# An order of its own for the last pairs of an attention and feed-forward kernel

## The diff under test

Steps 0 to 29 stay. From pair 30 on the loop is replaced by a written-out list for each engine. Pair 31's scores and V product come ahead of pair 29's up product. For pairs 29 to 31 the butterflies on g are no longer done: `cond2_turned` sums over the four blocks of x1 in PSUM with the weights or their negative, which GpSimd makes, so that the second condition gives g after both stages. For pair 31 the second transform is one float32 matmul per half on the squares (no high and low parts), the first two butterfly stages and the quantising go by halves of the blocks, and the last down product, the addition and the store by halves of the columns; pair 31's feed-forward uses banks 0 and 1. The number of bare matmuls falls, and they go to another bank.

```diff
+            def cond2_turned(c):
+                pe.wait_ge(d_x1, c + 1)
+                pe.wait_ge(p_neg, c - TAIL + 2)
+                dst, w = cond_out(ps67), (w2_in[:, c % 2, :], neg_w2(c))
+                for n in range(KC):
+                    for e in range(2):
+                        r = slice(e * T, e * T + T)
+                        for f in range(2):
+                            for m in range(KC):
+                                sign = ((m & n) ^ ((m & n) >> 1)) & 1
+                                x0 = m * P + f * T
+                                mm = pe.matmul(dst[f * T:f * T + T, e, n, :], x1_of(c)[r, x0:x0 + T], w[sign][r, :],
+                                               start=(m == 0), stop=(m == KC - 1))
+                mm.then_inc(s_g, 1)
...
+            def hadamard2_whole(half):
+                pe.wait_ge(a_sq, 2 * LAST + half + 1)
+                pe.matmul(bank[half], had, sq[:, 4 * half:4 * half + 4, :].rearrange("p a b -> p (a b)"),
+                          start=True, stop=True).then_inc(s_f2, 1)
...
+            def last_down():
+                pe.wait_ge(d_out, LAST)
+                for blocks in range(2):
+                    pe.wait_ge(d_q2t, NPAIR + blocks)
+                    for half in range(2):
+                        for k in range(4 * blocks, 4 * blocks + 4):
+                            mm = pe.matmul(bank[2 + half][:, 0:D // 2], q2T[:, k, :], down_w[:, k, half * (D // 2):(half + 1) * (D // 2)],
+                                           start=(k == 0), stop=(k == FC - 1))
+                        if blocks == 1:
+                            mm.then_inc(s_down, 1)
...
-            for c in range(N_STEP):
-                if pair(c):
-                    scores(c)
+            for c in range(TAIL):
+                scores(c)
...
+            # TensorE
+            scores(30)
+            up(28, 0)
+            up(28, 1)
+            o_product(29)
+            hadamard2(28, 0)
+            hadamard2(28, 1)
+            v_product(30)
+            turn_p(30, 0)
+            cond2_turned(29)
+            turn_p(30, 1)
+            turn_max(28)
+            hadamard1(29)
+            spread_scale(28)
+            scores(31)
+            v_product(31)
+            turn_q1(29)
+            pv(30)
+            up(29, 0)
+            up(29, 1)
+            down(27)
+            o_product(30)
+            hadamard2(29, 0)
+            hadamard2(29, 1)
+            cond2_turned(30)
+            down(28)
+            hadamard1(30)
+            turn_p(31, 0)
+            turn_max(29)
+            turn_p(31, 1)
+            spread_scale(29)
+            turn_q1(30)
+            pv(31)
+            up(30, 0)
+            up(30, 1)
+            o_product(31)
+            hadamard2(30, 0)
+            hadamard2(30, 1)
+            cond2_turned(31)
+            down(29)
+            hadamard1(31)
+            turn_max(30)
+            keep_clock(8, up_w[:, 0, :], bank[7])
+            turn_q1(31)
+            keep_clock(2, up_w[:, 0, :], bank[7])
+            up(31, 0)
+            spread_scale(30)
+            up(31, 1)
+            hadamard2_whole(0)
+            hadamard2_whole(1)
+            down(30)
+            keep_clock(14, up_w[:, 0, :], bank[7])
+            turn_max(31)
+            keep_clock(4, up_w[:, 0, :], bank[7])
+            spread_scale(31)
+            keep_clock(6, up_w[:, 0, :], bank[7])
+            last_down()
...
+            # ScalarE, from pair 31's exponentials on
+            exp(31, 0)
+            exp(31, 1)
+            copy_v(31)
+            copy_o(30)
+            squares(29)
...
+            # VectorE, between pair 29's first transform and pair 30's residual
+            apply_scale2(28)
+            add_alibi(31, 0)
+            add_alibi(31, 1)
+            round1(29)
+            row_max(31, 0)
+            row_max(31, 1)
+            copy_q1t(29)
+            less_max(31, 0)
+            less_max(31, 1)
+            split_o(30)
+            round2(28)
+            add_out(27)
+            clip2(28)
+            exp_sum(31, 0)
+            exp_sum(31, 1)
...
+            # VectorE, the end
+            fly0(31, 0)
+            last_fly1(0)
+            fly0(31, 1)
+            last_fly1(1)
+            last_fly2()
+            col_max(31)
+            add_out(30)
+            max2(31)
+            limit2(31)
+            invert2(31)
+            scale2(31)
+            back2(31)
+            last_quantised(0)
+            last_quantised(1)
+            last_out(0)
+            last_out(1)
```

More of the change, by code:

```diff
@@ L147, in adaln_attn_ffn @@
         s_stored = [sem(f"s_stored_{i}") for i in range(2)]
+        p_neg = sem("p_neg")
         s_h = sem("s_h")
@@ L222, in adaln_attn_ffn @@
         LAST_JOB = 4 * (NPAIR - 2)
+        LAST = NPAIR - 1
+        TAIL = NPAIR - 2
         def pair(p):
@@ L245, in adaln_attn_ffn, with x1_of, ffn_banks, f2_out @@
         pv_out = ps67[:, :].rearrange("p (b n) -> p b n", b=2)[:, :, 0:2 * P].rearrange("p b (a t) -> p b a t", a=KC // 2)
+        def x1_of(c):
+            if c == TAIL - 1:
+                return h_sum[:, 0].rearrange("p a b -> p (a b)")
+            return (x1 if c < TAIL else x_res)[:, c % 2, :]
+        def ffn_banks(f):
+            return ps01 if f == LAST else ps45
+        def f2_out(f):
+            return ffn_banks(f)[:, :].rearrange("p (m t) -> p m t", m=FC)
+        def neg_w2(c):
+            return x_in[:, c % 2, 0:T]
         def by_bank(t):
@@ L337, in _ @@
                     load_cond1(c + 6, c + 5)
-                if pair(c - 3):
+                if c - 3 == LAST:
+                    for half in range(2):
+                        n = slice(half * (D // 2), (half + 1) * (D // 2))
+                        sp.wait_ge(d_out, NPAIR + half)
+                        sp.dma_start(out[bass.ds(LAST * P, P), n], out_sb[:, LAST % 2, n]).then_inc(s_stored[LAST % 2], 16)
+                elif pair(c - 3):
                     sp.wait_ge(d_out, c - 2)
@@ L345, in _ @@
             sp.wait_ge(s_stored[0], 16 * (NPAIR // 2))
[L346 removed]
+            sp.wait_ge(s_stored[1], 16 * (NPAIR // 2 + 1))
         @block.tensor
@@ L381, in scores @@
             def scores(c):
+                if c > 0:
+                    pe.wait_ge(a_pt, 2 * c)
                 pe.wait_ge(a_qk, N_JOBS + 8 * (c // 2))
@@ L415, in v_product @@
                     pe.wait_ge(s_wlo, 3)
-                else:
+                elif c < LAST:
                     pe.wait_ge(d_x1, c)
@@ L462, in o_product @@
                 pe.wait_ge(d_olo, c + 1)
-                if next_group(c):
+                if c < TAIL:
                     pe.wait_ge(a_qk, jobs_done(c, 3))
@@ L524, in down @@
                 pe.wait_ge(d_q2t, f + 1)
-                if next_group(f + 2):
+                if f < TAIL - 3:
                     pe.wait_ge(a_qk, jobs_done(f + 2, 2))
-                elif pair(f + 2):
-                    pe.wait_ge(a_v, f + 3)
-                elif pair(f + 1):
+                elif f == TAIL - 3:
+                    pe.wait_ge(a_v, NPAIR)
+                elif f == TAIL - 2:
+                    pe.wait_ge(a_v, NPAIR - 1)
+                else:
                     pe.wait_ge(d_x1, f + 2)
-                else:
-                    pe.wait_ge(d_out, f - 1)
                 for k in range(FC):
@@ L598, in _ @@
                     hadamard2(c - 2, 1)
-                if next_group(c) and c != 1:
+                if c != 1:
                     qk(c, 0)
@@ L604, in _ @@
                     cond2(c - 1)
-                if pair(c) and c > 0:
+                if c > 0:
                     v_product(c)
@@ L608, in _ @@
                     next_cond1(c)
-                if next_group(c):
-                    qk(c, 1)
+                qk(c, 1)
                 if c == 1:
                     w_total(1)
-                if c == NPAIR:
-                    keep_clock(12, up_w[:, 0, :])
                 if pair(c - 1):
                     hadamard1(c - 1)
-                if c == NPAIR + 1:
-                    keep_clock(22, up_w[:, 0, :])
                 if pair(c - 2):
                     turn_max(c - 2)
-                if pair(c):
-                    turn_p(c, 0)
@@ L623, in _ @@
[L623 to L628, removed]
+                turn_p(c, 0)
+                qk(c, 2)
+                turn_p(c, 1)
                 if pair(c - 2):
                     spread_scale(c - 2)
[L631 to L634, removed]
+                qk(c, 3)
@@ L718, in copy_odd @@
                 act.wait_ge(s_f2, 2 * f + half + 1)
-                odd = ps_f2[:, 4 * half:4 * half + 4].rearrange("p (a two) t -> p a two t", two=2)[:, :, 1]
+                if f == LAST:
+                    act.wait_ge(d_q2t, LAST)
+                odd = f2_out(f)[:, 4 * half:4 * half + 4].rearrange("p (a two) t -> p a two t", two=2)[:, :, 1]
                 act.activation(hid_odd[:, 2 * half:2 * half + 2, :], odd, ACT.Copy).then_inc(a_odd, 1)
```

(219 more changed lines are left out.)

25 lines of the change are left out of this document (9 added, 16 removed).

## What the kernel has to compute

```python
# x: 64 batches of (64 tokens, 512 features); every batch picks its own 64x64 weights
h  = einsum('bct,bcd->bdt', x, w1[i]) + b1[i]          # condition 1, along the tokens
q, k, v = h @ Wq.T, h @ Wk.T, h @ Wv.T                 # 16 heads of 32
a  = softmax(q k^T / sqrt(32) + alibi)                 # causal
x1 = x + (a v) @ Wo.T
g  = einsum('bct,bcd->bdt', x1, w2[j])                 # condition 2
u  = quant8(fwht(g)) @ ternary(w_up).T                 # 512 -> 1024, Walsh-Hadamard first
u  = square(relu(u))
out = x1 + quant8(fwht(u)) @ ternary(w_down).T         # 1024 -> 512
```

## Where the time went without the edit

| | |
|---|---|
| median of three runs | 761.53 us |
| profiled execution | 763.7 us, span 761.9 us |
| mean granted TensorE clock | 0.982 |
| TensorE matmul busy | 727.9 us (96%) |
| TensorE weight load busy | 616.3 us (81%) |
| VectorE busy | 668.4 us (88%) |
| ScalarE busy | 421.9 us (55%) |
| GpSimd busy | 214.3 us (28%) |

### Its profile

The page is one execution under the profiler, slowest core; times in us unless marked ns, Lnnn a source line. Parts: engine busy times, 40 slices in busy tenths (PEclk is TensorE's granted clock), DMA queues, the critical chain, the costliest instruction groups (busy, mean ns, idle before and its releaser), DMA issues.

```text
span 761.9 us, 23166 instructions
## 1 busy us (share of the span) xinstructions
PE 727.9 (96%) x9637; PEld 616.3 (81%) x9671; DVE 668.4 (88%) x1346; ACT 421.9 (55%) x844; POOL 214.3 (28%) x228
## 2 busy tenths in 40 slices
PE   7888999999999999999999999999999999997777
PEld 4777888888888888888888888888888888886643
DVE  3596999999999999999999999999999999988866
ACT  2478566556565565556565565565665665564421
POOL 1123333222333333222333332223333332122300
PEclk9899999999999999999999999999999999998979
DMA  7651111011111111111111110111111010110000
GB/s 235 226 182 37 37 50 41 28 34 52 49 51 50 51 49 27 40 36 51 50 50 51 51 45 23 35 49 50 50 51 50 31 31 31 30 31 16 6 11 28
DMA packets 37422, 39.91 MB, mean 52 GB/s; under 512 B 21189, under 2 KB 21317, under 8 KB 37317
## 3 DMA queue, kind: packets, MB, share of 16 engines
q1 hardware_dynamic: 34180, 32.04, 13.7%
q10 hardware_dynamic: 3136, 6.39, 2.4%
HBM read 30.02 MB, written 8.39 MB: 50 GB/s over the span
## 4 chain that ended last, share of the span: by engine, by line
PE 83%; DVE 8%; ACT 3%; POOL 2%; DMA 2%; issue 1%; SPq 1%; ACTq 0%; DVEq 0%
PE bank L367 43%; PE bank L499 8%; PE bank L535 7%; PE bank L391 4%; PE bank L357 4%; PE bank L481 4%; PE bank L508 4%; PE bank L437 4%; PE bank L454 3%; POOL gT L264 2%; DMA v_kd<-in_L_attn_Wv_dram 2%; PE bank L489 1%; DVE hid L264 1%; PE bank L519 1%; DVE hid L982 1%
## 5 line engine op out<-in xcount | busy, mean ns | idle before, releaser
L264 POOL TENSOR_TENSOR gT<-gT 128x256 f32<-128x256 f32 x124 | 107.2, 884 | 454.7 <-ACT gT L696 452.3
L264 DVE TENSOR_TENSOR hid<-hid 128x512 f32<-128x512 f32 x128 | 100.7, 828 | 0.0
L671 ACT ACTIVATE v_kd<-bank 64x256 f32<-64x256 f32 x128 | 48.5, 379 | 73.6 <-PE bank L367 72.5
L367 PE MATMUL bank<-h_hi,wk_hi 128*128 128x256 f32 x252 | 74.5, 296 | 5.6 <-ACT kT L660 5.6
L367 PE MATMUL bank<-h_hi,wq_hi 128*128 128x256 f32 x256 | 75.0, 293 | 0.0
L367 PE MATMUL bank<-h_lo,wq_hi 128*128 128x256 f32 x256 | 72.6, 284 | 0.0
L367 PE MATMUL bank<-h_hi,wq_lo 128*128 128x256 f32 x256 | 72.6, 283 | 0.0
L367 PE MATMUL bank<-h_hi,wk_lo 128*128 128x256 f32 x252 | 72.0, 286 | 0.0
L367 PE MATMUL bank<-h_lo,wk_hi 128*128 128x256 f32 x252 | 71.9, 285 | 0.0
L707 ACT ACTIVATE late<-bank 128x512 f32<-128x512 f32 x64 | 37.6, 588 | 60.3 <-PE bank L499 60.2
L1124 POOL TENSOR_TENSOR s<-s,srow 128x512 f32<-128x512 f32 x64 | 66.6, 1044 | 11.2 <-DVE srow L885 11.2
(11 more groups left out here) (126 smaller groups left out, 1946.9 us busy)
## 6 DMA issues: line engine op xcount, KB each, us to landing
x_in<-in_x_dram SPq DMA_DIRECT2D x32, 256.0 KB, 2.6
x_res<-in_x_dram SPq DMA_DIRECT2D x32, 256.0 KB, 3.4
out_dram<-late SPq DMA_DIRECT2D x32, 256.0 KB, 3.4
w_in<-in_L_cond_weights_dram SPq DMA_DIRECT2D x126, 16.0 KB, 2.4
bias_in<-in_fside_8xS_dram SPq DMA_DIRECT2D x62, 32.0 KB, 3.2
k_bd<-in_L_attn_Wk_dram ACTq DMA_DIRECT2D x1, 1024.0 KB, 5.4
s<-in_L_attn_Wq_dram ACTq DMA_DIRECT2D x1, 1024.0 KB, 6.7
v_kd<-in_L_attn_Wv_dram ACTq DMA_DIRECT2D x1, 1024.0 KB, 11.9
```

The costliest lines, as they stand in the source:

```text
L264: eng.tensor_tensor(dv[:, :, n], sv[:, :, 0], sv[:, :, 1], op).then_inc(done, 1)
L367: mm = pe.matmul(dst, lhs(a, k), rhs(b, k), start=(k == 0 and n == 0), stop=(k == KC - 1 and n == 2))
L671: ins = act.activation(v_kd[b * T:b * T + T, c % 4, e], blocks[e * T:e * T + T, :, b, :], ACT.Copy)
```

## Measured

About level: a run takes 0.46% less time than it did.

| | before | after |
|---|---|---|
| median of twenty runs | 762.39 us | 758.86 us |
| ratio | | 0.9954 (95%: 0.9938 to 0.997) |
| profiled execution, span | 763.7 us, 761.9 us | 757.46 us, 755.7 us |
| mean granted TensorE clock in it | 0.982 | 0.998 |

The change makes the kernel 3.5 us faster, 0.46%; 7.4 us were forecast against this median (6.5 against the median of three). One of the twenty runs after, 812.52 us at a mean granted clock of 0.832, is a slow one and is left out of the ratio.

The account below looks back on a forecast made before the run. Latency and order were taken to bound the last 88 us, from pair 30's scores on; 65 us of VectorE work, 15 idle and last store and 1.5 hand-overs give 81.5, saving 6.5 of 761.5: 755 us, range 750.5 to 759.5.

Parts of the forecast that it names:

- The step that failed: Conditions of pairs 29 to 31: four times the matmuls of a plain 0.69 us one, so 2.8 us, 2.1 more than before.
- 15 us of idle time and last store: VectorE from pair 30's scores to the end: some 15 us without work, found by walking its new order with profiled durations.
- GpSimd's 2.39 and 2.19 us out of the chain: Butterflies on g on GpSimd, in pair 30's chain of waits and the same for pair 29: removed, turned conditions replace them.
- VectorE's butterflies on hid (the second transform), 1.6 us per pair: With GpSimd silent they fall from 1.84 and 2.22 to 1.20 and 1.22 us: about 1.6 us back per pair, twice.
- Pair 31's scores 4 us earlier: In the end stretch, pair 31's scores start 4 us earlier, ahead of pair 29's up product.
- Most of the new stretch is VectorE's work: From pair 30's scores to the end: VectorE's work stays about 65 us of the forecast 81.5 us.
- The 88 us of before: Stretch from pair 30's scores to the end in the kernel before: some 88 us, bound by latency and order.
- The last pair: Pair 31's feed-forward: loses its high and low parts, and the last up product's 3.59 us can shorten by 1 us.
- The way to the other side: VectorE waits behind late copies, down products and low-clocked TensorE; 2 to 3 us lost per last three pairs: 763 us; slower: 0.04.

## Afterwards

### Why the prediction was right in its direction and wrong in its size

**The main cause.** The measured 3.5 us come from the feed-forward of the last pair, which the change does by halves and without high and low parts. With this last part alone, its order and its bare matmuls included, put into the kernel before, that kernel took 759.56 us against 763.9 (ratio 0.9944, 0.9925 to 0.9962), which is all of the gain; with the last pair in one piece again, and everything else as changed, it took 762.69 us against 762.8 (0.9994, 0.998 to 1.0008). So the new order and the turned conditions together brought nothing clear of the noise: each turned condition takes 4.92 us of TensorE on the chain of waits, where 2.8 us were forecast. With its matmuls sent in turn to the four quarters of TensorE (64x64 parts of its array) it takes 2.1 us, and the kernel 755.94 us beside 759.46: these 3.5 us are as much again as was measured, and close to what the forecast had too much (7.4 us from the median before, against 3.5).

**The step that failed.** The prediction took a plain condition, 32 records in 0.69 us, and multiplied by four: 2.8 us for a turned one. It then added up the stretch along VectorE, with TensorE only within its 15 us of idle time and last store. The price was wrong, and TensorE's part was longer than that. The plain condition changes quarter from one matmul to the next; the turned one sums four blocks, with the sum as its innermost loop, so four matmuls in a row go to the same quarter. 128 records then take 4.92 us, 38 ns each, against 22 ns in the plain one and 16 ns with the loops exchanged. The mean duration of one record is no help: its median is 218 ns in all of these. The starts of the records show why: a quarter starts a record every 58 ns in all three, and it is the order that decides how many quarters run side by side. The Trainium skill, "TensorEngine Tiling (Array Packing)", Key Properties, says that tiles operate independently and that different tiles can execute LdWeights and Matmul in parallel. The trace agrees where the quarters change, 2.1 us against 4.92 us for the same products. And the condition was on the chain, three times, 14.8 us, with the first transform behind it on TensorE. Not all of this could be had back: with the quarters in turn the three conditions are 8.5 us shorter and the kernel 3.5 us faster, for the chain then runs mostly through VectorE.

**GpSimd's 2.39 and 2.19 us out of the chain.** The prediction counted them for pair 30 and "the same for pair 29". For pair 29 that reads the trace wrongly: its butterflies took 4.63 us of GpSimd from 684.06 us, but the chain of before runs through VectorE there and holds none of them. For pair 30 they went, and the time from pair 30's scores to pair 31's q1T copy (the copy of its quantised first transform, just ahead of its up product) fell from 63.9 to 63.0 us only, for 4.23 us more of TensorE came in for each pair (4.92 instead of 0.69). In the old order the turned conditions alone made the kernel slower, 765.94 us against 763.9. What goes with them in the new order is a busy TensorE: the granted clock was 1.00 in that part after the change and 0.87 before it. The new order needs that: with it and the last pair's pieces, but plain conditions and butterflies, the kernel took 764.86 us, ratio 1.0029, where the same pieces in the old order gave 0.9944.

**VectorE's butterflies on hid (the second transform), 1.6 us per pair.** Right as a duration: 1.29 us each instead of 1.84 and 2.22. Not right as a gain: VectorE was then early, and waited 1.65 us for TensorE before it took the maximum of pair 31's first transform.

**Pair 31's scores 4 us earlier.** Right: they start 17.7 us behind pair 30's, where it was 21.4. With the last pair in one piece (762.69 us against 762.8) nothing of this reached the end: the new order and the turned conditions took what they gave.

**Most of the new stretch is VectorE's work.** 81.5 us were forecast from pair 30's scores to the end (65 of VectorE's work, 15 of idle time and last store, 1.5 of hand-overs), and 83.0 us were measured, in two traces, 66.0 of them VectorE's work; with the quarters in turn 79.3 us. The miss of 1.5 us is less than the 3.7 us of the condition, so the forecast's other terms were on the whole too long, and that the sum came out so near is in part luck.

**The 88 us of before.** They were read off one execution. That execution, 763.7 us, lay 1.3 us above the median of twenty, with a TensorE clock that had fallen to 0.66 and 0.59 in stretches. That is probably why a stretch 4.8 us shorter in the traces is 3.5 us in the medians; with one trace of that kernel it is not shown. Its runs do go with the clock: of 23 more runs the fastest took 760.65 us at a mean granted clock of 0.989, the slowest 767.07 us at 0.978. Where pair 30's scores start differs by up to 2.8 us between executions, which no kernel here changes.

**The last pair.** The prediction named the missing high and low parts without a price of their own, and gave 1 us to the up product. In the trace 3.0 us went between the q1T copy and the column maximum (12.2 to 9.2), and 0.8 behind it. Before, the second transform's first copy came 7.6 us behind the q1T copy: behind an up product at a low clock (3.59 us at 0.51), ScalarE's high part, VectorE's low part, and the down product and bare matmuls that stood ahead of the transform on TensorE. After, it came 4.4 us behind, with the up product's halves in 1.07 and 1.06 us at 1.00. With the last pair's part alone in the old order the up product still took 3.23 us, and 2.5 of the 3.0 us went all the same, so the clock has the smaller share. How the halves of the quantising, of the down product and of the store share in the 0.8 us was not tried.

**The way to the other side**, 763 us with VectorE waiting behind late copies and a TensorE at a low clock, did not come: in both traces of the changed kernel the clock is 1.00 from pair 30's scores to the end. It was a real danger for this order: with plain conditions and butterflies in it the clock fell to 0.77 in stretches, and the kernel took 764.86 us, 5.4 us more than the changed kernel.

### What to carry to other kernels

Four times the matmuls is four times the time only in the same sequence of positions in the array: from the first start to the last, 32 records of the plain condition take 0.48 us, 128 of the turned one 1.88 us with the quarters in turn, and 4.77 us in runs of four. So read the time from start to start of a whole group, not the duration of a record, and look at which quarter follows which. When several things change together, take the trace at a few fixed points of each kernel and see between which of them the time went; here most of it went behind the last point where the new order could act. A gain read as the difference of two single traces carries the spread of both.

### What was not expected of the hardware

The same 64 products of 64x64 blocks in float32 took 4.92 us of TensorE in runs of four on one quarter and 2.1 us with the quarters in turn, both at a granted clock of 1.00, with records of the same 218 ns (two records are one matmul of the program). In turn, a record starts every 15 ns on average: four within 20 ns, the next four 58 ns after these. On one quarter a record starts every 58 ns in either order.
